# Attention of an audio tower on one core: scores computed a second time, key by query, instead of transposing the probabilities

## The chip, the core and the metric
One core of a Trainium2 chip runs the whole program. Its engines are TensorE (PE: matrix products into PSUM; PEld: its weight loads), VectorE (DVE), ScalarE (ACT), GpSimd (POOL) and SyncE (SP, which here only issues DMAs). Each works through its own instructions in order, and they wait for each other through semaphores. The time is that of the device, in microseconds, from three runs.

## The reference, cut to what matters
For each of 32 batches (B), with C = 626 frames of D = 128 features, H = 4 heads of 32:

```python
h = mdct(x)                                  # frames of 256 samples, hop 128: 626 x 128
x1 = layernorm(h)
# local attention: only the 5 largest scores of a row count
scores = Q1 @ K1.T / sqrt(32)                # per head, 626 x 626
kth    = top_k(scores, 5)[0][..., -1:]
local  = softmax(where(scores >= kth, scores, -inf)) @ V1  -> @ Wo1.T + bo1
# global attention, on the output of the local one
glob   = softmax(Q2 @ K2.T / sqrt(32)) @ V2                -> @ Wo2.T + bo2
h = h + layernorm(x1 + glob) * gamma + beta
# one expert's feed-forward per two batches
n = layernorm(layernorm(h)) ... x_attn = n @ attn_w.T + ...
y = gelu(x_attn @ fc1_w.T + b) @ fc2_w.T + b
out = h + gelu(y @ next_w.T + b)
```

All is float32. The scores need more than one rounded product: Q and K are each split into a rounded part "hi" and a rest "lo", and hi*hi + hi*lo + lo*hi is one product over 96 rows (`stack`, three times 32 rows) in the format fp32r.

## The kernel before
A software pipeline over batches. An iteration (a period) has two phases of 20 slots: phase X works on attention 1 of one batch, phase Y on attention 2 of the batch before. A slot is one tile of queries (128, the last 114) of one head.

In a slot TensorE makes the scores of tile k (query rows by 626 keys, L584 and L585) in one of two buffers `scores`; VectorE finds the eight largest (L812, phase X) or the maximum (L815, phase Y); ScalarE takes the exp (L726, or L731 in phase Y, which also sums the row); in phase X VectorE compares with the fifth largest, multiplies and sums in one pass (L828). Three slots later (`LAG`) TensorE transposes the probabilities of that tile in five pieces (L597), and VectorE and ScalarE copy them from PSUM to `probT` (L417). When the tiles of a half (384 or 242 queries) are turned, TensorE forms the weighted sums of the values, four heads in four strips of 32 columns (`values`, L608). The inverse of the row sums is made wide, spread by a product with the identity (`spread1`, `spread2`, L654) and multiplied in (L881).

Everything else is cut into "units" (`UNITS`: mdct, turn, q1, k1, v1, q2, k2, v2, wo2, turn_n, mix, up, down, next). A table gives each a slot; PE writes it to one of two `spare` banks, and the engine named in `TAKER` copies it away. `JOBS` places VectorE's statistics and inverses and ScalarE's two gelus, gelu_out in Y slot 13 and gelu_up in Y slot 15. GpSimd computes norms, residuals and the split into hi and lo (L1019, L1023). SP copies hi and lo into the stack with 24 DMAs per attention (L507). The order on each engine is the order of the code; there is no scheduler. Iterations -1 to 3 and the last five are written out, 26 run in a hardware loop (`Fori`, L479).

Of the kernel before, what the change touches and what calls it, by code (L numbers as in the profile page):

```python
# [7 lines left out]
F32 = mybir.dt.float32  # L31
# [5 lines left out]
P = 128  # L37
# [18 lines left out]
PROBS = 4  # L56
LAG = 3
LEAD = 1


def rows(t):

    return min(P, C - t * P)


class Iteration:

    def __init__(self, index, first=None):  # L70
        self.index, self.looped = index, first is not None
        self.like = first if self.looped else index

    def at(self, f):
        if not self.looped:
            return f(self.index)
        start, step = f(self.like), f(self.like + 1) - f(self.like)
        return self.index * step + (start - step * self.like)


class Plan:


    X, Y = 0, 1

# [5 lines left out]
            1: [("v1", 0, 0), ("v1", 0, 1)],  # L91
            2: [("k2", -1, 0), ("k2", -1, 1)],
            3: [("spread2", -2, 1), ("pv2", -2, 1)],
            8: [("wo2", -2, 0), ("wo2", -2, 1)],
            9: [("down", -3, 0)],
            10: [("down", -3, 1)],
            11: [("v2", -1, 0), ("v2", -1, 1)],
            12: [("turn", 1, 0), ("turn", 1, 1)],
            13: [("q1", 1, 0), ("q1", 1, 1)],
            14: [("spread1", 0, 0), ("pv1", 0, 0)],  # L100
        },
        Y: {
            0: [("k1", 1, 0)],
            1: [("k1", 1, 1), ("turn_n", -2, 0)],
            2: [("turn_n", -2, 1)],
            3: [("spread1", 0, 1), ("pv1", 0, 1)],
            8: [("mix", -2, 0), ("mix", -2, 1)],
            9: [("up", -2, 0), ("next", -3, 0), ("next", -3, 1)],
            10: [("up", -2, 1), ("up", -2, 2)],
            11: [("q2", 0, 0), ("q2", 0, 1)],  # L110
            12: [("up", -2, 3), ("up", -2, 4), ("up", -2, 5)],
            13: [("up", -2, 6), ("up", -2, 7)],
            14: [("spread2", -1, 0), ("pv2", -1, 0)],
# [3 lines left out]
    BLOCKS = ((0,), (1,), (2,), (3,), (4,))  # L117


    TAKER = {"q1": ("act", "act"), "k1": ("act", "act"), "q2": ("act", "act"), "k2": ("act", "act"),  # L120
             "v1": ("act", "act"), "v2": ("act", "act"), "mdct": ("act", "act"), "turn": ("dve", "act"),
             "turn_n": ("act", "dve"), "spread1": ("dve", "dve"), "spread2": ("act", "act"), "mix": ("dve", "act"),
             "up": ("dve", "dve", "dve", "dve", "dve", "dve", "dve", "act"), "down": ("act", "act"),
             "wo2": ("dve", "dve"), "next": ("act", "act")}

    COPIES = {X: [("act", "act"), ("dve", "act"), ("act", "act"), ("dve", "act")],
              Y: [("dve", "dve"), ("dve", "dve"), ("dve", "dve"), ("dve", "act")]}


    LATE = {"act": {"spread2": 2, "q2": 0}, "dve": {}}  # L130

    ORDER = {("pe", X): ("score", "turn", "units"),
             ("pe", Y): ("score", "turn", "units"),
             ("act", X): ("copies", "results", "jobs"),
             ("act", Y): ("copies", "results", "jobs"),
             ("dve", X): ("results", "copies", "jobs", "mask"),
             ("dve", Y): ("copies", "jobs", "results")}
# [3 lines left out]
            2: [("inverse2", -2, 1)],  # L141
            3: [("stats_h", 1, 0)],
            10: [("stats_hh", -2, 0)],
            12: [("inverse1", 0, 0)],
            16: [("stats_h2", -2, 0)]},
        Y: {
            2: [("inverse1", 0, 1)],
            13: [("gelu_out", -3, 0)],
            14: [("inverse2", -1, 0)],
            15: [("gelu_up", -2, 0)]},  # L150
    }

    def __init__(self, batches):
        self.batches = batches

        self.loop = (4, batches - 2)
# [6 lines left out]
    def phase_exists(self, j, phase):  # L163
        return 0 <= j - phase < self.batches

    def phases_before(self, j, phase=0):

        n = sum(self.phase_exists(i, q) for i in range(j) for q in (0, 1))
        return n + (phase == 1 and self.phase_exists(j, 0))

    def tile(self, it, phase, slot, lag=0):


        k, back = slot - lag, 0
        if k < 0:
            k += TILES
            phase, back = (0, 0) if phase == 1 else (1, 1)
        if not it.looped and not self.phase_exists(it.like - back, phase):
            return None
        return phase, -back - phase, k, back  # L180

    def number(self, it, tile):

        phase, _, k, back = tile
        return it.at(lambda j: TILES * self.phases_before(j - back, phase) + k)
# [4 lines left out]
    def taker(self, name, part):  # L190

        takers = self.TAKER.get(name, ("dve",))
        return takers[part % len(takers)]

    def results(self, it, phase, slot, engine):


        found = []
        for place in range(slot - len(self.BLOCKS) - 1, slot + 1):
            for n, u in enumerate(self.slot_units(it, phase, place)):  # L200
                last = len(self.BLOCKS) - 1 if u[0][:2] == "pv" else 0
# [897 lines left out]
```

## Time and profile before

| | us |
|---|---|
| median of 3 runs | 3254.63 (3251.82 to 3257.6) |
| the profiled execution: span | 3250.9 |
| around the span, to its own time (taken equal to the median) | 3.7 |
| PE busy | 2756.3 (85%) |
| PEld busy | 1914.8 (59%) |
| DVE busy | 2541.0 (78%) |
| ACT busy | 2059.2 (63%) |
| POOL busy | 1249.4 (38%) |
| mean granted clock of TensorE | 0.955 |

The span runs from the first to the last instruction. PE's busy time includes modelled ends of pipelined products, so that the distance from one start to the next is the better measure of what a group of products takes. The granted clock is a share of 2.4 GHz; TensorE runs at 2.4 or at 1.2 GHz, and a mean between is a mixture of the two.

### The profile page before, as it was taken

The page shows a single profiled execution, that of the slowest core. Times are in us where ns is not written, and L with a number is a line of the kernel's source. Part 1 is how long each engine was busy: PE and PEld are TensorE (multiplying, and loading weights), DVE is VectorE, ACT ScalarE, POOL GpSimd, SP SyncE. Part 2 cuts the span into 40 slices and gives each one's busy share as a digit, 9 for nine tenths or more (in the row PEclk, how much of TensorE's full clock was granted, in tenths as well). Part 3 has the DMA queues.
Part 4 walks back from the last instruction along what each step waited for, and adds up shares of the span by engine and source line. Part 5 has one row for each costly group of instructions (what it writes and reads, how often), then busy time and mean ns, then how long its engine had stood idle before and what let it go on. Part 6 is the DMA issues. An engine that isn't in the chain of part 4 may idle for free. (4 is left out here: it accounts for less than half of the span.)

```text
span 3250.9 us, 67737 instructions
## 1 busy us (share of the span) xinstructions
PE 2756.3 (85%) x18962; PEld 1914.8 (59%) x18962; DVE 2541.0 (78%) x5457; ACT 2059.2 (63%) x4636; POOL 1249.4 (38%) x2312
## 2 busy tenths in 40 slices
PE   4689888888888888888888889888889888889865
PEld 3455666566656566666566656566556556566543
DVE  3688888788788887888888788887888887888852
ACT  2566666666676666666666666666666666666642
POOL 2233344433344433344433344433344443334233
PEclk6899999999999999999999999999999999999987
DMA  2121332121332221232221332221232221232111
GB/s 66 47 76 49 83 83 66 59 67 55 82 82 66 59 70 52 82 82 66 61 69 52 82 82 66 63 71 48 82 82 66 68 74 50 73 82 79 31 49 33
DMA packets 118130, 215.99 MB, mean 66 GB/s; under 512 B 28016, under 2 KB 48048, under 8 KB 117936
## 3 DMA queue, kind: packets, MB, share of 16 engines
q1 hardware_dynamic: 117936, 214.12, 24.3%
q14 instruction: 160, 1.31, 0.1%
q8 instruction: 34, 0.56, 0.1%
HBM read 49.22 MB, written 31.23 MB: 25 GB/s over the span
## 5 line engine op out<-in xcount | busy, mean ns | idle before, releaser
L597 PE MATMUL turned<-ident,prob 128*128 128x128 f32 x6400 | 1027.4, 283 | 262.9 <-DVE probT L417 137.2
L597 PEld LDWEIGHTS turned<-ident,prob 128*128 128x128 f32 x6400 | 731.1, 144 | 471.1 <-ACT probT L417 243.7
L815 DVE TENSOR_REDUCE nbias<-scores 128x1 f32<-128x626 f32 (+1 forms) x640 | 515.4, 805 | 274.6 <-PE scores L585 274.4
L731 ACT ACTIVATE prob<-scores,nbias 128x626 f32<-128x626 f32 (+1 forms) x640 | 502.4, 785 | 350.9 <-DVE nbias L815 335.5
L812 DVE MAX8 top<-scores 128x8 f32<-128x626 f32 (+1 forms) x640 | 521.1, 815 | 231.2 <-PE scores L585 157.7
L584 PE MATMUL scores<-stack 96*128 96x314 f32 (+1 forms) x1280 | 560.5, 438 | 146.1 <-DMA stack<-hi 65.3
L417 DVE COPY probT<-turned 128x384 f32<-128x384 f32 (+3 forms) x1440 | 671.8, 494 | 3.5 <-PE turned L597 3.5
L828 DVE SCALAR_TENSOR_TENSOR prob<-scores,top,expd 128x626 f32<-128x626 f32 (+1 forms) x640 | 549.3, 858 | 43.6 <-ACT expd L726 43.5
L584 PEld LDWEIGHTS scores<-stack 96*128 96x128 f32 (+1 forms) x1280 | 244.1, 191 | 512.1 <-issue 241.8
L726 ACT ACTIVATE expd<-scores,nbias 128x626 f32<-128x626 f32 (+1 forms) x640 | 501.2, 783 | 20.8
L721 ACT ACTIVATE nbias<-top 128x1 f32<-128x1 f32 (+1 forms) x640 | 130.3, 204 | 566.0 <-DVE top L812 566.0
L608 PE MATMUL spare<-probT,val 128*32 128x384 f32 (+1 forms) x5120 | 471.6, 442 | 0.0
L933 POOL TENSOR_TENSOR part<-stat 128x5 f32<-128x5 f32 x96 | 19.6, 204 | 1058.0 <-DVE stat L867 1058.0
L417 ACT COPY probT<-turned 128x256 f32<-128x256 f32 (+3 forms) x1120 | 407.3, 396 | 7.8 <-PE turned L597 7.8
L585 PE MATMUL scores<-stack 96*128 96x312 f32 (+1 forms) x1280 | 399.1, 312 | 0.0
L585 PEld LDWEIGHTS scores<-stack 96*128 96x128 f32 (+1 forms) x1280 | 247.2, 193 | 17.0 <-issue 3.9
L1031 POOL TENSOR_TENSOR gz<-z,row 128x640 f32<-128x640 f32 x32 | 49.3, 1540 | 401.1 <-ACT z L463 401.1
L1023 POOL TENSOR_TENSOR lo<-lo,hi 128x626 fp32r<-128x626 f32 x128 | 191.8, 1519 | 0.0
L682 PE MATMUL spare<-xaT,expert 128*128 128x242 f32 (+1 forms) x512 | 165.0, 435 | 17.6 <-DVE gT L876 17.1
L608 PEld LDWEIGHTS spare<-probT,val 128*32 128x32 f32 x5120 | 102.6, 108 | 100.4 <-issue 75.6
L1019 POOL TENSOR_SCALAR hi<-lo 128x626 fp32r<-128x626 f32 x128 | 91.4, 721 | 172.9 <-ACT lo L740 170.4
L686 PE MATMUL spare<-gT,expert 128*128 128x242 f32 (+1 forms) x512 | 147.7, 432 | 4.2 <-ACT gT L754 3.0
(116 smaller groups left out, 3630.2 us busy)
## 6 DMA issues: line engine op xcount, KB each, us to landing
stack<-hi SPq DMA_DIRECT2D x1024, 78.2 KB, 2.1
stack<-lo SPq DMA_DIRECT2D x512, 78.2 KB, 2.1
spill<-hx SPq DMA_DIRECT2D x32, 640.0 KB, 3.0
hxp<-spill SPq DMA_DIRECT2D x32, 640.0 KB, 4.0
expert<-experts SPq DMA_DIRECT2D x32, 514.5 KB, 3.6
h_old<-h SPq DMA_DIRECT2D x32, 320.0 KB, 2.5
xt<-xT SPq DMA_DIRECT2D x32, 313.5 KB, 4.7
out<-gz SPq DMA_DIRECT2D x32, 256.0 KB
```

The source lines that it names most:

```text
L417: copy(probT[half][:, h, blocks[0]:blocks[1], at:at + m], src).then_inc(turned_free[part], 1)
L584: pe.matmul(scores[0:m, k % 2, S0:S1], q, kk[:, 0:N0], start=True, stop=True)
L585: pe.matmul(scores[0:m, k % 2, S1:S0 + C], q, kk[:, N0:C], start=True, stop=True).then_inc(scores_full, 1)
L597: mm = pe.transpose(turned[:, part, b * P:b * P + m], prob[0:m, k % PROBS, j * P:(j + 1) * P], ident[0:m, 0:m])
L608: mm = pe.matmul(spare[h * DK:(h + 1) * DK, bank, 0:n_c], v[:, j, h * DK:(h + 1) * DK], probT[part][:, h, j, :], start=(j == 0), stop=(j = ...
L682: mm = pe.matmul(o[:, 0:n_c], expert[:, k * P:(k + 1) * P], xaT[:, lo_c:lo_c + n_c], start=True, stop=True)
L726: act.activation(expd[0:m, k % 2, :], src, ACT.Exp, bias=bias).then_inc(exp_done, 1)
L731: act.activation(prob[0:m, k % PROBS, 0:C], src, ACT.Exp, bias=bias, accum_out=rsum[0:m, k:k + 1]).then_inc(probs_ready[k % 2], 1)
L812: dve.max(top[0:m, k % 2, :], src).then_inc(top_found, 1)
L815: dve.tensor_reduce(nbias[0:m, k % 2:k % 2 + 1], src, AX.X, ALU.max, negate=True).then_inc(bias_ready[1], 1)
L828: dve.scalar_tensor_tensor(prob[0:m, k % PROBS, 0:C], scores[0:m, k % 2, S0:S0 + C], top[0:m, k % 2, TOPK - 1:TOPK], expd[0:m, k % 2, :], ...
L1023: pool.tensor_tensor(lo[a][:, w, :], whole, hi[a][:, w, :].bitcast(F32), ALU.subtract).then_inc(split[a], 1)
```

## The change
The probabilities are no longer turned. The scores are computed twice. The first time, query by key as before, they serve only statistics: the eight largest (`top`) or the negative maximum (`most`) of each row. From these a limit per query and head is formed (`limits`): for attention 2 minus the maximum, for attention 1 minus the mean of the fifth and sixth largest, with a term for ties. Its hi and lo parts are turned by a product with the identity (units `rows1`, `rows2`), copied to `limit_row`, and sent by DMA as eight more rows into the query side of the stack (`send_limits`); the key side has ones and zeros there. The second product (`turn`), key by query, over 104 rows, thus gives score minus limit, already turned. Two heads at a time, ScalarE takes the exp of it straight from PSUM into `prob`, the operand of the weighted sums. For attention 1 VectorE then sets to zero what is below one (`mask`, in place). The row sums, now across partitions, are products with a matrix of ones (`sums`), again four heads in four strips; VectorE takes their reciprocals in pieces of 128 or 121 columns and multiplies (`finish`).

`scores` and `turned` have one buffer each of two banks; `product` and `total` are one bank each; `spare` keeps two. The stacks are doubled (a, b) by the parity of the batch, hi and lo are one each for both attentions; ScalarE rounds to hi from PSUM and VectorE forms lo, so GpSimd splits nothing any more. The second product of attention 1 runs in phase Y of the same iteration, that of attention 2 in phase X of the next. Both gelus stand in X slot 1. An output is ready two iterations later than before: 38 iterations in place of 36; the loop covers iterations 8 to 29, two in one pass.

The core of the diff:

```diff
-        scores = ctx.enter_context(nc.psum_tensor("scores", [P, 2, 1024], F32))
+        scores = ctx.enter_context(nc.psum_tensor("scores", [P, 1024], F32))
         turned = ctx.enter_context(nc.psum_tensor("turned", [P, 2, 512], F32))
+        product = ctx.enter_context(nc.psum_tensor("product", [P, 512], F32))
+        total = ctx.enter_context(nc.psum_tensor("total", [P, 512], F32))
...
+    S_OFF = (0, -1)
+    T_OFF = (-2, 0)
+    T_ATTN = (1, 0)
...
+    SUMS = ((6, 8, 10, 12, 14), (17, 19, 21, 22, 23))
+    VALUES = ((7, 9, 11, 13, 15), (18, 20, 21, 22, 23))
+    INVERSE = (((15, 0, 128), (15, 128, 128), (16, 256, 128)), ((24, 0, 121), (24, 121, 121)))
+    PRODUCT = (16, 25)
     JOBS = {
         X: {
...
+            1: [("gelus", -4, 0), ("limits2", -2, 1)],
+            3: [("stats_h", 1, 0)],
+            4: [("stats_hh", -3, 0)],
+            13: [("limits1", 0, 0)],
...
+            def turn(it, phase, k):
+                off, a = plan.T_OFF[phase], plan.T_ATTN[phase]
+                half, j, pair = k // 10, k % 10 // 2, k % 2
+                lo_c, n_c = HALF[half]
+                if k % 10 == 0:
+                    pe.wait_ge(limits_in[a][half], batch(it, off, 16, 16))
+                if it.looped or TILES * plan.t_before(it.like, phase) + k >= 1:
+                    pe.wait_ge(turned_free, t_number(it, phase, k))
+                m = rows(j)
+                both = stack[a][(it.parity + off) % 2]
+                for x in (0, 1):
+                    h = 2 * pair + x
+                    mm = pe.matmul(turned[0:m, x, 0:n_c], both[:, 1, h, j * P:j * P + m], both[:, 0, h, lo_c:lo_c + n_c],
+                                   start=True, stop=True)
+                mm.then_inc(turned_full, 1)
...
+            def sums(it, back, phase, half, j):
+                n_c, m = HALF[half][1], rows(j)
...
+                for h in range(H):
+                    mm = pe.matmul(total[h * DK:(h + 1) * DK, 0:n_c], ones[0:m, :], prob[0:m, j, h, 0:n_c],
+                                   start=(j == 0), stop=(j == NT - 1))
...
+                act.activation(prob[0:m, j, 2 * pair:2 * pair + 2, 0:n_c], turned[0:m, :, 0:n_c], ACT.Exp).then_inc(turned_free, 1)
...
+                dve.wait_ge(turned_free, t_number(it, 1, k + 1, back))
+                dve.scalar_tensor_tensor(here, here, KEPT, here, ALU.is_ge, ALU.mult).then_inc(masked, 1)
...
+                        one = dve.reciprocal(inverse[:, at:at + size], total[:, at:at + size])
```

On TensorE, in phase Y of a period in the loop, two neighbouring slots read as follows before (`turned` are the transposes, `spare` the units):

```order
L584 MATMUL scores<-stack2 128x314
L585 MATMUL scores<-stack2 128x312
L597 MATMUL turned<-ident,prob 128x128 x5
L682 MATMUL spare<-xaT,expert 128x384
L682 MATMUL spare<-xaT,expert 128x384
L584 MATMUL scores<-stack2 128x314
L585 MATMUL scores<-stack2 128x312
L597 MATMUL turned<-ident,prob 128x128 x5
```

and after (`stack2a` is a stack of attention 2, `stack1b` of attention 1, `total` the row sums, `product` the weighted sums):

```order
L560 MATMUL scores<-stack2a 128x314
L561 MATMUL scores<-stack2a 128x312
L575 MATMUL turned<-stack1b 128x242 x2
L607 MATMUL product<-prob,val1 32x384 x4
L672 MATMUL spare<-xaT,expert 128x384
L560 MATMUL scores<-stack2a 128x314
L561 MATMUL scores<-stack2a 128x312
L575 MATMUL turned<-stack1b 128x242 x2
L593 MATMUL total<-prob,ones 32x384 x4
```

Five transposes have become two products, and a group of sums stands in every second slot beside the weighted groups.

On ScalarE, after, X slots 1 to 3, with the two gelus of `gT` and `gz` between the exps:

```order
L711 ACTIVATE prob<-turned 128x768
L413 COPY xf<-spare 128x512
L729 ACT_TABLE_LOAD
L729 ACTIVATE gT<-gT 128x2504
L732 ACTIVATE gz<-gz 128x640
L711 ACT_TABLE_LOAD
L711 ACTIVATE prob<-turned 128x768
L413 COPY xf<-spare 114x128
```

Before, the two gelus stood two slots apart in phase Y, each between two table loads; two loads have gone.

On VectorE, after, X slots 3 to 5 (`inverse` and `total` belong to attention 1's second half):

```order
L779 MAX top<-scores 128x8
L859 BN_STATS stat<-hraw 128x6 x5
L779 MAX top<-scores 128x8
L842 RECIPROCAL inverse<-total 128x121 x2
L859 BN_STATS stat<-hh 128x6 x5
L779 MAX top<-scores 128x8
L847 TENSOR_TENSOR attnT1<-product,inverse 128x242
```

and before, X slots 3 to 5:

```order
L812 MAX top<-scores 128x8
L828 SCALAR_TENSOR_TENSOR prob,rsum<-scores,top,expd 128x626
L867 BN_STATS stat<-hraw 128x6 x5
L828 SCALAR_TENSOR_TENSOR prob,rsum<-scores,top,expd 128x626
L812 MAX top<-scores 128x8
```

The mask has moved to the other phase, and long reciprocals with the statistics of `hh` stand between two maxima.

## Rows read from the trace of the kernel before

**Rows 1.** Windows of one X and one Y phase (start:end, length, busy per engine); gelus.
```profile
1558.60:1611.00 52.40, 45.29 (x313) 31.39 (x309) 43.30 (x100) 32.41 (x82) 27.15 (x56) 0.97 0.22 56
1611.00:1656.70 45.70, 40.41 (x284) 28.49 (x284) 36.04 (x72) 32.09 (x66) 11.87 (x17) 0.96 0.30 83
...
1355.58 2.29 ACT L754 ACTIVATE gT<-gT 128x2504 f32<-128x2504 f32 x1
...
1550.18 2.29 ACT L754 ACTIVATE gT<-gT 128x2504 f32<-128x2504 f32 x1
```

**Rows 2.** Timeline of PE and PEld: start, length, engine, line, operation, tiles.
```profile
1549.58 0.40 PE L584 MATMUL scores<-stack 96*114 96x314 f32 x1
1549.82 0.31 PE L585 MATMUL scores<-stack 96*114 96x312 f32 x1
1549.97 0.71 PE L597 MATMUL turned<-ident,prob 128*128 128x128 f32 x5
1550.61 0.85 PE L608 MATMUL spare<-probT,val 128*32 128x384 f32 x8
1551.39 0.40 PE L584 MATMUL scores<-stack 96*114 96x314 f32 x1
...
1549.67 0.18 PEld L585 LDWEIGHTS scores<-stack 96*114 96x114 f32 x1
...
508.85 0.61 PE L608 MATMUL spare<-probT,val 128*32 128x242 f32 x8
509.39 0.41 PE L584 MATMUL scores<-stack 96*128 96x314 f32 x1
```

**Rows 3.** Timeline of PE: a unit of ten product records and the start behind it.
```profile
499.12 1.29 PE L648 MATMUL spare<-mat,x1T 128*128 128x128 f32 x10
500.17 0.39 PE L584 MATMUL scores<-stack 96*128 96x314 f32 x1
```

**Rows 4.** Groups by line and shape, VectorE: busy us, mean ns, idle before.
```profile
L828 DVE SCALAR_TENSOR_TENSOR prob<-scores,top,expd 128x626 f32<-128x626 f32 x512 | 439.4, 858 | 33.3 <-ACT expd L726 33.2
L812 DVE MAX8 top<-scores 128x8 f32<-128x626 f32 x512 | 417.1, 815 | 213.2 <-PE scores L585 140.9 <-issue 66.1
L815 DVE TENSOR_REDUCE nbias<-scores 128x1 f32<-128x626 f32 x512 | 411.8, 804 | 147.9 <-PE scores L585 147.7
L848 DVE RECIPROCAL rinv<-rsum 128x12 f32<-128x12 f32 x64 | 13.9, 218 | 0.0
L848 DVE RECIPROCAL rinv<-rsum 128x4 f32<-128x4 f32 x64 | 10.8, 168 | 0.0
```

**Rows 5.** Timeline of ACT and PE around the two gelus of an iteration.
```profile
1544.20 0.74 ACT L751 ACTIVATE gz<-gz 128x640 f32<-128x640 f32 x1
...
1548.89 1.28 ACT L754 ACT_TABLE_LOAD   x1
...
1554.71 0.40 PE L584 MATMUL scores<-stack 96*114 96x314 f32 x1 [1.45 <-ACT prob L731]
```

**Rows 6.** PE behind idle stretches; a window with the clock; a wait of DVE.
```profile
493.90 0.72 PE L597 MATMUL turned<-ident,prob 114*128 114x114 f32 x5 [3.23 <-DVE probT L417]
494.46 4.05 PE L627 MATMUL spare<-mat,xt 128*128 128x128 f32 x20
...
301.41 2.40 PE L627 MATMUL spare<-mat,xt 128*128 128x128 f32 x20
...
1563.30:1567.60 4.30, 4.30 (x25) 4.30 (x26) 3.26 (x8) 1.62 (x4) 0.00 (x0) 0.60 0.00 2
...
DVE top L812 <- issue: 66.1, 25, 2.8
```

**Rows 7.** SP's issues on the timeline; DMAs by name: KB each, median us to landing.
```profile
1525.45 4.96 SPq L507 DMA_DIRECT2D stack<-hi  x8
...
stack<-hi SPq DMA_DIRECT2D x1024, 78.2 KB, 2.1
```

**Rows 8.** Waits of PE: us in total, times, longest.
```profile
PE scores L584 <- DMA stack<-hi: 65.3, 31, 21.1
```

More of the change, by code:

```diff
@@ L102 @@
-        Y: {
[L103 to L113, printed above, removed]
-        },
-    }
@@ L117 @@
[L117 to L137, printed above, removed]
+            1: [("wo2", -3, 0)],
@@ L151 @@
     }
+    MASK_LAG = 2
     def __init__(self, batches):
         self.batches = batches
-        self.loop = (4, batches - 2)
+        self.loop = (8, batches - 2)
+        self.last = batches + 5
         self.unit_total = {}
@@ L190, in taker @@
     def taker(self, name, part):
-        takers = self.TAKER.get(name, ("dve",))
+        takers = self.TAKER[name]
         return takers[part % len(takers)]
     def results(self, it, phase, slot, engine):
[L198 to L201, printed above, removed]
-                if place + last + self.LATE[engine].get(u[0], LEAD) == slot:
-                    found.append((place, n, u))
-        return found
+        place, back, q = slot - self.LATE[engine], 0, phase
+        if place < 0:
+            place, back, q = place + TILES, 1 - phase, 1 - phase
+        return back, q, place
     def units_before(self, j, phase, slot, n):
@@ L473, in take, with qk_parts, qk_count, staged @@
             i.then_inc(spare_free[bank], 1)
+        def qk_parts(name, part):
+            a, w = int(name[-1]) - 1, int(name[0] == "k")
+            bias = ((fcol[:, 0:1], bk1), (fcol[:, 1:2], fcol[:, 2:3]))[a][w]
+            return a, w, bias, HALF[part]
+        def qk_count(it, off, w, part):
+            return batch(it, off, 4, 2 * w + part + 1)
+        def staged(engine, it, a, off, w, part):
+            other = off - 2 if a == 0 else off + 1
+            if part == 0 and (it.looped or 0 <= it.like + other < B):
+                engine.wait_ge(stacked[1 - a][w], batch(it, other, 192, 192))
         def iterations(engine, body):
-            for j in range(-1, plan.loop[0]):
+            first, end = plan.loop
+            for j in range(-1, first):
                 body(Iteration(j))
-            with engine.Fori(*plan.loop) as i:
-                body(Iteration(i, plan.loop[0]))
-            for j in range(plan.loop[1], B + 3):
+            with engine.Fori(first, end - 1, 2) as i:
+                body(Iteration(i, first))
+                body(Iteration(i + 1, first + 1))
+            for j in range(end, plan.last):
                 body(Iteration(j))
@@ new lines, in values @@
+            def values(it, back, phase, half, j):
+                a, off = plan.T_ATTN[phase], plan.T_OFF[phase]
+                n_c, m = HALF[half][1], rows(j)
+                if j == 0:
+                    if half == 0:
+                        done(pe, it, off - back, ("v" + "12"[a], 0), ("v" + "12"[a], 1))
+                    if it.looped or 2 * plan.t_before(it.like - back, phase) + half >= 1:
+                        pe.wait_ge(product_free, half_number(it, phase, half, back))
+                for h in range(H):
+                    mm = pe.matmul(product[h * DK:(h + 1) * DK, 0:n_c], val[a][0:m, j, h * DK:(h + 1) * DK], prob[0:m, j, h, 0:n_c],
+                                   start=(j == 0), stop=(j == NT - 1))
+                mm.then_inc(block_done, 1)
@@ L867, in job, with unit @@
                         dve.bn_stats(stat[:, s, t, :], buf[:, t, :]).then_inc(stats_part[s], 1)
-            def unit(it, phase, slot, n, u):
+                elif name.startswith("limits"):
+                    limits(it, off, int(name[-1]) - 1, part)
+            def unit(it, back, phase, slot, n, u):
                 name, off, part = u
```

683 lines of the change are left out of this document (345 added, 338 removed).

## The prediction
> **What bounds the kernel now.** I read the stretches of one period first, then single slots on the timeline, then the groups by line, and the waits last. A period (one iteration: phase X with the scores of attention 1, phase Y with those of attention 2, 20 slots each) takes 97.3 us: two of them lie between the gelus at 1355.58 and 1550.18 [rows 1]. Its X stretch is 52.4 us long and its Y stretch 45.7. In both TensorE (45.29, 40.41) and VectorE (43.30, 36.04) are near full and ScalarE is at two thirds [rows 1]. So no engine has a free phase, and a period is TensorE's work plus the stalls of a tight ring. "Busy" overstates TensorE, since each modelled end reaches past the next start. From start to start a smooth slot is 0.39 us of scores (1549.58 to 1549.97), 0.64 for five transposes, 0.78 for a weighted sum of 384 columns; one of 242 columns takes 0.54 (508.85 to 509.39) [rows 2]. A product of ten records of 128 columns takes 1.05 [rows 3].
>
> **TensorE's work, before and after.** Before: 40 slots x (0.39 + 0.58 for five transposes, which are cheaper next to full work) = 38.8; 20 weighted groups, ten of each size, 13.3; all other units about 23.8 (estimated by their columns from [rows 2, 3]). Sum 75.9, so about 21 us of a period are stalls.
> After: a slot has the same scores, 0.39, and in place of five transposes two products of 384 or of 242 columns. The nearest row is the score pair itself (314 and 312 columns, 0.39); with one more change of weights I take 0.46, bounds 0.39 and the transposes' 0.64. 40 x 0.85 = 34.0. The row sums, formerly an accumulator's by-product, become 20 groups of "ones" in four column strips, the same shape as the weighted groups: another 13.3, so 26.6. The spreading of the inverses (2.8) goes, the turning of the limits (2.2) comes: units 23.2. Sum **83.8**: the ten copies and 200 transposes that go save TensorE only 4.8, the sums cost 13.3.
> The Trainium skill (TensorE: Matmul & The Clock Gate, Part 3) says that a weight load runs under a running product only if it goes to other rows of the array. The load of 0.18 us at 1549.67 stands in the middle of the score product that began at 1549.58, on the same 96 rows [rows 2]; the trace disagrees. By that rule four exposed loads would make a slot's base 1.3 us instead of 0.85; it is a rival below.
>
> **The other engines' work.** VectorE loses the copies out of the turned tiles and gains ten reciprocals of 128 or 121 columns per period, eight roundings, 24 small ones for limits. Maximum 0.815, reduce 0.805 stay. The mask reads 768 or 484 elements instead of 626 at 0.858: 1.0 and 0.7. Reciprocals: 12 columns 0.218, 4 columns 0.168, so 6.25 ns a column: 0.94 for 128. From the other side, a pass at the reduce's 1.3 ns a column would be about 0.3. I take 0.94: same operation [rows 4]. Sum about 70 per period. ScalarE: 40 exps (by the gelus' 0.83 ns an element [rows 5] about 0.85 for 768, 0.61 for 484; I take 0.9 and 0.65), all unit results, one gelu block: about 56. Neither sets the period by its sum; what counts is where they stand, because the rings get shorter: **one** score buffer and **one** turned buffer where there were two, and PE runs in order. Scores k+1 can start only when maximum k is done: 0.55 from start to modelled end [rows 2], 0.81 [rows 4] and about 0.1 of handovers, 1.5 us per slot at least.
>
> **The stalls after, place by place.**
> 1. *The gelu block, X slot 1.* Both gelus now stand together between exp 1 and exp 2: table 1.28, 2.29, 0.74 (from 1544.20), table 1.28 = 5.6 us [rows 5], behind wo2's copy. Turn 3 waits for exp 2. Counted from the end of slot 1: copy 0.7, block 5.6, exp 0.9 = 7.2; PE is at turn 3 after slot 2 (2.1) and its scores (0.4). Stall 4.7; queued behind turn 3 on PE are two groups of each sum, the limits' turning and scores 4, so VectorE starves too and nothing catches up. wo2's second copy waits behind the block as well, and with it GpSimd's chain to turn_n, which I cost at nothing: about 31 us of GpSimd's work ends far ahead of Y1, and the last 10 us by Y7, one slot before turn_n. Before, the longer gelu hole of 4.9 us ends in a PE wait of only 1.45, since ScalarE had slots in hand [rows 5].
> 2. *Clock.* After 3.23 us of idle the 20 products of the MDCT took 4.05, and 2.40 in a batch outside the loop [rows 6]; in the 4.3 us after another edge the mean granted clock is 0.60, most of them at 1.2 instead of 2.4 GHz [rows 6]. I charge 1.3 behind the hole.
> 3. *VectorE's heaps.* X4: maximum, two reciprocals, five statistics = 0.8 + 1.8 + 1.4 = 4.0 where PE has 0.85 of work in each of X4 and X5: 2.9 more than the two slots' PE work and ring. X15 and X16 (three reciprocals, rounding, product: 5.5 against 3.7 plus one slot's slack): 1.1. Y4 and Y5, with masks: 2.0. Y15 and Y16: 6.2 against 3.6: 1.9. Y1: 0.3. Sum 8.2; with reciprocals at 0.3 it is about 2.
> 4. *Slots shorter than the ring* (X16 to X19, Y0, Y5, Y16): 0.9.
> 5. *Limits for Y0.* SP sends q1's twelve stack pieces, 0.62 us each (eight in 4.96), only after the rounding in X15, then the limits, which land 2.1 later [rows 7]: 1.9 + 7.5 + 0.6 + 2.1 = 12.1 after X15 starts; PE wants them at about 10.4. I charge 1.5, bounds 0 and 3. Behind the limits only k1's twelve pieces queue, with 13 slots of cover. Four limit DMAs come, the 48 stack pieces stay; two stack copies per attention keep them off the readers.
> Sum 16.6, period **100.4** without a loop's edge.
>
> **The edge and the ends.** VectorE waits 2.64 us (66.1 over 25) for its own instructions at the loop's back edge [rows 6], and about 2.5 of it shows. So the period before is 94.8 without the edge, and 26 edges cost 65; after, two batches share a pass, 11 passes, 27: 38 saved. 61 phases, 30.5 periods, are full in both. Outside them six lone phases of about 33 (one ring of 1.5 to 1.6 us) replace three of 48, but the two stack waits at start and end, 21.1 the longest [rows 8], lose cover to them: together +13.
> Total: 3254.6 (the profiled span 3250.9 plus 3.7 around it, equal to the median of the runs) + 30.5 x (100.4 - 94.8) = 171, - 38, + 13: **3400 us**.
>
> **Rivals.**
> A, *the heaps melt* (not slower): reciprocals of long rows at 0.3, limits in time (0.3). Period 83.8 + 6.0 + 2 + 0.9 + 0.3 = 93.0; -55 - 38 + 13 = 3175. For it: four- and twelve-column rows say little of a stream. Against: they differ by 50 ns for eight columns. It decides below a period of 95.6. Chance 0.15.
> B, *the hole is hidden as before*: 1.45 instead of 4.7 + 1.3, period 95.8: 3260. Against: one turned buffer. Chance 0.12.
> C, *the holes add up*: the reciprocals at 1.3 us and the clock down behind X4 and Y4 too: +7 per period, 3613. For it: PE has 0.85 of work in slots of 2 to 4 us. Chance 0.15.
> D, *weight loads exposed*: + 40 x 0.43, +17 per period: 3925. Against: the load at 1549.67. Chance 0.03.
> My forecast, 3320 to 3500: 0.55.
>
> **How the numbers follow.** A measurement of this kernel tells about 0.2% (6.5 us) from no change. Faster: A, half of B, a little of the forecast's lower tail: 0.22; within 0.2%: 0.04; slower: 0.74. The range takes in B and most of C and cuts A's centre off: 3200 to 3570.
>
> **What would show it.** In the profile after: a PE wait of 4 to 5 us on the turned tile behind the gelus once per period; reciprocals of 0.9 us; PE waits on VectorE's maximum at X5, X6, Y5, Y16; groups of ones 0.54 and 0.78 apart; a granted clock below 0.95; lone phases of about 33 us. Reciprocals near 0.3, or a gelu wait under 2 us, would prove me wrong, and so would a slot base above 1 us.

## The result, and the profile after

The changed kernel takes **3656.57 us** (median of four runs, 3649.53 to 3666.46) against 3254.01 (3251.82 to 3257.6): a ratio of 1.1245, interval 1.1223 to 1.1267. It is slower, as forecast, but by 403 us where 145 were forecast, and the range ended at 3570. The forecast missed.

Of the page of after, the span and the busy time with its share of it, and the mean granted clock:

```profile
span 3652.1 us, 62532 instructions
PE 3033.5 (83%) x20242; PEld 1791.5 (49%) x20242; DVE 2117.7 (58%) x3889; ACT 1599.7 (44%) x2622; POOL 1053.7 (29%) x2059
...
core 0: 3652.1 us, clock 0.865
```

VectorE, ScalarE and GpSimd all have less to do than before and stand idle more. TensorE's busy time rose, though it has hardly more to do (83.3 us a period against some 82.6, worked out under e1), because it ran slower: the mean granted clock went from 0.955 to 0.865. As each stretch is at 2.4 or at 1.2 GHz, 2 x (1 - 0.865) x 3652 = 986 us ran at the low level, against 2 x 0.045 x 3251 = 293 before.

Two neighbouring phases after, a phase X and, in the second row, the phase Y before it (columns as in [rows 1]: stretch, length, PE, PEld, DVE, ACT, POOL busy, granted clock, DMA share, GB/s), and three short stretches of stalls in the same phases:

```profile
2039.00:2097.20 58.20, 48.32 (x330) 29.10 (x328) 29.50 (x60) 28.76 (x45) 19.61 (x38) 0.88 0.33 85
1988.50:2039.00 50.50, 43.24 (x306) 25.30 (x306) 36.88 (x62) 21.40 (x37) 13.55 (x26) 0.90 0.16 40
...
2047.30:2052.00 4.70, 0.59 (x4) 0.33 (x3) 1.78 (x6) 4.66 (x5) 0.00 (x0) 0.78 0.01 2
2052.00:2056.20 4.20, 3.50 (x23) 1.65 (x23) 0.00 (x0) 1.61 (x3) 3.23 (x4) 0.50 0.00 0
2061.20:2065.20 4.00, 3.96 (x14) 1.99 (x15) 1.11 (x2) 0.81 (x1) 4.00 (x6) 0.50 0.00 0
```

X grew from 52.4 to 58.2 and Y from 45.7 to 50.5 [rows 1]. The last two rows are what was priced too low: behind the gelus, and again behind VectorE's heap at X5, TensorE is busy at a clock of 0.50. The timeline of PE shows the same places (start, length, operation with its tiles; in brackets the idle time ahead of it and what ended it):

```profile
1992.46 1.01 PE L575 MATMUL turned<-stack1a 104*128 104x384 f32 x2 [3.45 <-DMA stack1a<-limit_row]
...
2052.70 1.01 PE L575 MATMUL turned<-stack2b 104*128 104x384 f32 x2 [4.81 <-ACT prob L711]
2053.64 1.03 PE L593 MATMUL total<-prob,ones 114*32 114x242 f32 x8
2054.44 1.03 PE L607 MATMUL product<-prob,val 114*32 114x242 f32 x8
2055.25 1.01 PE L638 MATMUL spare<-ident,limit 128*8 128x128 f32 x4
2056.19 0.63 PE L560 MATMUL scores<-stack1b 96*128 96x314 f32 x1
...
2061.24 0.63 PE L560 MATMUL scores<-stack1b 96*128 96x314 f32 x1 [2.30 <-DVE top L779]
2062.70 1.51 PE L593 MATMUL total<-prob,ones 128*32 128x384 f32 x8
2064.14 2.45 PE L646 MATMUL spare<-attnT,wf 128*128 128x384 f32 x4
```

Three stalls stand here, on the limits' transfer (3.45), on the exp behind the gelus (4.81) and on the maximum (2.30). The group of sums behind the second takes 0.80 from start to start (2053.64 to 2054.44), where 0.54 was forecast [rows 2], and the one behind the third 1.44 (2062.70 to 2064.14) in place of 0.78.

Summed over all periods that run in a steady state (22 of them, from PE's idle times and the clock's records), a period is **109.5 us**. PE is idle for 16.0 of it. For 27.8 the clock is at its low level, and in some 24 of these PE is not idle; half of that, 12 us, is the most that the slow clock can cost.

### The profile page after: what moved, and what is told of

Its sections match the earlier page's. It is cut to its first block and busy times, and to the rows that moved or that the text cites. A ratio compares the mean times of both kernels' runs of the same rounds, so it can differ in the third digit from the quotient of the medians.

```text
span 3652.1 us, 62532 instructions
## 1 busy us (share of the span) xinstructions
PE 3033.5 (83%) x20242; PEld 1791.5 (49%) x20242; DVE 2117.7 (58%) x3889; ACT 1599.7 (44%) x2622; POOL 1053.7 (29%) x2059
## 5 line engine op out<-in xcount | busy, mean ns | idle before, releaser
L711 ACT ACTIVATE prob<-turned 128x768 f32<-128x768 f32 (+3 forms) x1280 | 888.0, 694 | 863.4 <-PE turned L575 831.1
L782 DVE TENSOR_REDUCE most<-scores 128x1 f32<-128x626 f32 (+1 forms) x640 | 513.2, 802 | 428.9 <-PE scores L561 423.6
L593 PE MATMUL total<-prob,ones 128*32 128x384 f32 (+2 forms) x5120 | 537.8, 496 | 25.0 <-DVE inverse L842 23.3
L830 DVE SCALAR_TENSOR_TENSOR prob<-prob 128x768 f32<-128x768 f32 (+3 forms) x640 | 531.4, 831 | 15.7 <-ACT prob L711 15.7
L607 PE MATMUL product<-prob,val 128*32 128x384 f32 (+2 forms) x5120 | 522.2, 484 | 0.0
L842 DVE RECIPROCAL inverse<-total 128x128 f32<-128x128 f32 (+1 forms) x320 | 280.1, 910 | 49.2 <-PE total L593 49.2
L575 PE MATMUL turned<-stack2b 104*128 104x384 f32 (+3 forms) x640 | 167.1, 346 | 77.1 <-ACT prob L711 76.7
L575 PE MATMUL turned<-stack2a 104*128 104x384 f32 (+3 forms) x640 | 166.4, 344 | 74.8 <-ACT prob L711 74.6
L575 PE MATMUL turned<-stack1a 104*128 104x384 f32 (+3 forms) x640 | 168.6, 349 | 51.3 <-DMA stack1a<-limit_row 45.8
L575 PE MATMUL turned<-stack1b 104*128 104x384 f32 (+3 forms) x640 | 167.8, 348 | 38.4 <-DMA stack1b<-limit_row 37.3
```

The costliest lines, as they stand in the source:

```text
L575: mm = pe.matmul(turned[0:m, x, 0:n_c], both[:, 1, h, j * P:j * P + m], both[:, 0, h, lo_c:lo_c + n_c], start=True, stop=True)
L593: mm = pe.matmul(total[h * DK:(h + 1) * DK, 0:n_c], ones[0:m, :], prob[0:m, j, h, 0:n_c], start=(j == 0), stop=(j == NT - 1))
L607: mm = pe.matmul(product[h * DK:(h + 1) * DK, 0:n_c], val[a][0:m, j, h * DK:(h + 1) * DK], prob[0:m, j, h, 0:n_c], start=(j == 0), stop=(j ...
L711: act.activation(prob[0:m, j, 2 * pair:2 * pair + 2, 0:n_c], turned[0:m, :, 0:n_c], ACT.Exp).then_inc(turned_free, 1)
L782: dve.tensor_reduce(most[0:m, k:k + 1], src, AX.X, ALU.max, negate=True).then_inc(scores_free, 1)
L830: dve.scalar_tensor_tensor(here, here, KEPT, here, ALU.is_ge, ALU.mult).then_inc(masked, 1)
```

## The experiments

The theory after this profile: **the stalls are about as forecast, and the rest is the clock**, which falls behind every stall and makes the full work after it slow. Its rivals: the idle time itself was underestimated; TensorE's work was; or the lost time sits in one place, the gelus or the limits, and would go with it. All times below are medians of four runs (five for e6 and e7), the clock is that of the profiled execution; the kernel before took 3246.9 to 3249.6 us on the chips of e1 to e10.

| run | edit | us | ratio to before, interval | clock |
|---|---|---|---|---|
| after | | 3656.57 | 1.1245 (1.1223 to 1.1267) | 0.865 |
| e1 | products that fill the stalls | 3426.09 | 1.0543 (1.0523 to 1.0563) | 0.967 |
| e2 | limits sent first | 3521.82 | 1.0843 (1.0825 to 1.0861) | 0.880 |
| e3 | gelus one slot earlier | 3495.58 | 1.0766 (1.0744 to 1.0789) | 0.895 |
| e4 | VectorE's heaps spread | 3633.81 | 1.1198 (1.1179 to 1.1216) | 0.865 |
| e5 | e2 and e3 | 3337.01 | 1.0287 (1.0262 to 1.0311) | 0.925 |
| e6 | e5 and seven fillers | 3237.23 | 0.9963 (0.995 to 0.9977) | 0.962 |
| e7 | e6 and heaps partly spread | 3199.66 | 0.9851 (0.9837 to 0.9864) | 0.964 |
| e8 | e6, 16 of 20 groups of sums left out | 3132.26 | 0.9633 (0.9601 to 0.9665) | 0.929 |
| e9 | before, with five fillers | 3204.65 | 0.9862 (0.9846 to 0.9879) | 0.969 |
| e10 | e5, reciprocals replaced | 3133.34 | 0.9634 (0.9618 to 0.965) | 0.952 |

### e1: the stalls filled with work that nobody reads

```diff
+            WARM = {(0, 3): (0, 7), (1, 0): (0, 3), (0, 6): (2, 0), (1, 6): (2, 0), (1, 17): (1, 0), (1, 18): (1, 0), (0, 17): (1, 0)}
+
+            def warm(it, phase, slot, n):
...
+                for _ in range(n):
+                    pe.matmul(spare[:, bank, 0:384], ident[:], mat[:, 0:3, :], start=True, stop=True)
...
                         if plan.t_tile(it, phase, slot):
+                            warm(it, phase, slot, ahead[1])
                             turn(it, phase, slot)
```

The table gives (phase, slot) and how many products stand ahead of the scores and ahead of `turn`: 17 a period, into the `spare` bank of the next unit.

> The changed kernel with 18 products that nobody reads put on TensorE ahead of the places where it stands idle (seven of 384 columns ahead of turn 3 in X, three ahead of turn 0 in Y, two ahead of the scores of slot 6 in either phase, one ahead of X17, Y17, Y18). They take no wait away. Theory 1 (the period is 8 us longer than forecast because TensorE works at 1.2 GHz behind each of its stalls, some 28 us of a period): the low stretches shrink to under 10 us of a period, the period falls from 109.5 to 102 to 104, the time from 3657 to about 3450. Rival (the groups of products themselves cost more than the rows of before showed, whatever the clock): no gain, 3657 or up to 1 per cent more for the added work.

Measured: 3426.09, **230 us less with more work on TensorE**. The two phases, and the slot behind the gelus, of e1 (columns as above):

```profile
1920.80:1974.50 53.70, 50.31 (x349) 30.56 (x347) 29.50 (x60) 28.63 (x45) 19.60 (x38) 1.00 0.35 93
1875.10:1920.80 45.70, 43.58 (x319) 26.00 (x320) 37.26 (x62) 21.38 (x37) 14.02 (x26) 1.00 0.16 42
...
1929.59 4.68 PE L694 MATMUL spare<-mat,ident 128*128 128x384 f32 x14
1934.56 0.61 PE L575 MATMUL turned<-stack2b 104*128 104x384 f32 x2 [0.30 <-ACT prob L726]
1935.11 0.62 PE L593 MATMUL total<-prob,ones 114*32 114x242 f32 x8
1935.54 0.59 PE L607 MATMUL product<-prob,val 114*32 114x242 f32 x8
...
1936.46 0.41 PE L560 MATMUL scores<-stack1b 96*128 96x314 f32 x1
```

The same instructions from `turned` to the next scores take 1.90 us here (1934.56 to 1936.46) and 3.49 after (2052.70 to 2056.19). Nothing else differs there: the hole is as long as it was, it is only filled. The clock is 1.00 in both phases. Over the steady periods X is 54.0 and Y 47.0, sum 101.0. That gives the split that the prediction needed. Seven fillers take 4.68 with a modelled end, so about 0.65 each, 17 of them 11. (The expectation counts 18; 17 stood in the kernel.) Of the 101.0, PE is idle for 6.7, so its real work is 101.0 - 6.7 - 11 = **83.3**, where 83.8 was forecast. After, then, 109.5 = 83.3 of work + 16.0 idle + **10.2 of clock**. Both rivals about sizes fall: idle and work are right, and the clock is the gap.

The kernel before can be taken apart in the same way, which sets one reading of the prediction right. Over 24 of its periods in the loop a period is 97.2 us, with 12.1 of idle time and 5.0 at the low level, worth at most 2.5. That leaves some 82.6 for TensorE's work, where the prediction put 75.9 and 21 of stalls; e9 gives 82.6 by the same sum (95.4 - 8.9 idle - 0.6 of clock - 3.3 for five fillers). So of the 12.3 us by which a period grew, work is 0.7 (an estimate, as 83.3 and 82.6 are), idle time 3.9 and the clock 7.7 or more.

### e2: the limits sent ahead of the stack pieces

```diff
-                    send_stack(it, 0, 0, 1)
                 if plan.has(it, 0):
                     send_limits(it, 0, 0, 0)
                 if plan.has(it, 1):
+                    send_stack(it, 0, 0, 1)
                     send_stack(it, 0, 1, 1)
```

> Only SP's order: the limits of attention 1's first half are sent ahead of q1's twelve stack pieces, not behind them. The wait of 2.7 us ahead of Y's first turn goes. Theory 1: with it goes the low stretch behind it (5.5 us in Y0 and Y1), so 2.7 plus about 2.5 per period, 3657 to about 3500. Rival: only the wait goes, 2.7 or less per period, about 3575.

Measured: 3521.82, 135 us less. SP's queue after, ahead of phase Y, shows the cause (start, length, the tile that is sent, count):

```profile
1980.68 4.96 SPq L473 DMA_DIRECT2D stack1b<-hi  x8
1985.68 3.73 SPq L473 DMA_DIRECT2D stack1b<-lo  x4
1989.61 0.77 SPq L481 DMA_DIRECT2D stack1a<-limit_row  x1
```

Twelve issues stand ahead of the limits, as the prediction had it. They begin 2.05 us after X15's start (1980.68 behind 1978.63; 1.9 forecast) but take 8.9 us here and not 7.5 (1980.68 to 1989.61), since one of the four issues of `lo` took 1.8 us and not 0.6; why is not shown. Over all periods the median is 8.0. From the limits' issue to the product that waited for them it is 2.85 (2.7 forecast). And PE at the start of phase Y in e2:

```profile
1916.93 0.39 PE L560 MATMUL scores<-stack2b 96*128 96x314 f32 x1 [0.35 <-DVE top L779]
1917.15 0.31 PE L561 MATMUL scores<-stack2b 96*128 96x312 f32 x1
1917.30 0.51 PE L575 MATMUL turned<-stack1a 104*128 104x384 f32 x2
1917.74 0.62 PE L607 MATMUL product<-prob,val 128*32 128x242 f32 x8
```

The product on `stack1a` follows the scores at once (1917.30 behind 1917.15), where after waited 3.45 us for `limit_row`. Over all steady periods of e2 slot Y0 falls from 4.59 to 1.59 and Y1 from 4.62 to 3.25, although only the wait in Y0 was removed: a mean of 2.4 us of idle time on the limits cost 4.4. The difference, 1.4 in Y1 and 0.6 in Y0, is the clock behind one wait.

### e3: the gelus one slot earlier

```diff
-            1: [("gelus", -4, 0), ("limits2", -2, 1)],
+            0: [("gelus", -4, 0)],
+            1: [("limits2", -2, 1)],
...
-             "v1": ("act",), "v2": ("act",), "mdct": ("act",), "turn": ("act",), "turn_n": ("act",),
+             "v1": ("act",), "v2": ("act",), "mdct": ("dve",), "turn": ("act",), "turn_n": ("act",),
```

The block then stands beside the slots in which PE has the long MDCT unit, and VectorE takes the MDCT's result, since ScalarE is in the block.

> The gelu block of ScalarE moves from X slot 1 (behind wo2's copy) to X slot 0 (right behind exp 0), and VectorE copies the MDCT's result instead of ScalarE; slots 0 and 1 hold 7 us of TensorE's work. The wait of 4.8 us ahead of turn 3 shrinks to about 1. Theory 1: the low stretch behind it (X3 to X4, perhaps to X7) goes too, 6 to 9 us per period, 3657 to about 3430. Rival: 3.8 per period alone, about 3540.

Measured: 3495.58, 161 us less, some 65 less than expected. ScalarE's block is unchanged in length, and PE's wait behind it is nearly gone. From e3, PE and then ScalarE:

```profile
1964.56 1.15 PE L659 MATMUL spare<-mat,attnT 128*128 128x128 f32 x8 [0.38 <-DVE hraw L391]
1966.94 0.61 PE L576 MATMUL turned<-stack2b 104*128 104x384 f32 x2 [0.94 <-ACT prob L712]
...
1960.56 1.28 ACT L730 ACT_TABLE_LOAD   x1
1961.85 2.29 ACT L730 ACTIVATE gT<-gT 128x2504 f32<-128x2504 f32 x1
1964.05 0.72 ACT L733 ACTIVATE gz<-gz 128x640 f32<-128x640 f32 x1
1964.78 1.28 ACT L712 ACT_TABLE_LOAD   x1
```

4.81 of idle time became 0.38 and 0.94 at two places. The clock stayed low in X6 for 3.86 us a period, behind VectorE's heap, as after (4.54). That was the part of the expectation that missed: the gelus were not what lowered it there. The wait for the limits in Y0 also grew by 0.3 us a period (2.4 to 2.7), which took back some of the gain.

### e4: VectorE's heaps spread

```diff
-    SUMS = ((6, 8, 10, 12, 14), (17, 19, 21, 22, 23))
-    VALUES = ((7, 9, 11, 13, 15), (18, 20, 21, 22, 23))
-    INVERSE = (((15, 0, 128), (15, 128, 128), (16, 256, 128)), ((24, 0, 121), (24, 121, 121)))
-    PRODUCT = (16, 25)
+    SUMS = ((6, 8, 10, 12, 14), (18, 19, 21, 22, 23))
+    VALUES = ((7, 9, 11, 13, 15), (19, 20, 21, 22, 23))
+    INVERSE = (((15, 0, 128), (16, 128, 128), (17, 256, 128)), ((24, 0, 121), (25, 121, 121)))
+    PRODUCT = (17, 25)
...
-            4: [("stats_hh", -3, 0)],
+            6: [("stats_hh", -3, 0)],
```

> VectorE's heaps are spread: the five reciprocals of a half stand in slots 15, 16, 17 and 24, 25 instead of 15, 15, 16 and 24, 24, the statistics of hh go from X4 to X6, the sums of the second half begin one slot later. TensorE's idle at X5, Y5, X16, Y16 and Y17 (6.5 us of a period) falls to about 3. Theory 1: with part of the low stretches behind it, 5 to 7 us per period, about 3470. Rival: 3.5 per period, about 3550. Should the stalls only move to the next slot, nothing.

Measured: 3633.81, 23 us less, next to nothing. The idle time moved. In X5 it fell from 2.00 to 0.39 a period, but X18 got 1.24, Y6 1.15 and Y18 0.72, so that it summed to 14.8 in place of 16.0. The clock's low time stayed at 28.1. The third case of the expectation came out, stalls that only move. A finer cut of the same work in a ring with one buffer here chose which slot waits.

### e5: e2 and e3 together

> The limits sent first and the gelus moved to X slot 0, together, without added products. The two alone took 135 and 161 us off 3657. Theory 1 (each stall costs itself and the half-clock stretch behind it, and the places are independent): they add, 3657 - 296 = about 3360, with a mean clock of 0.91. Rival (one stall takes over what another gives back): clearly less than the sum, 3420 or more.

Measured: 3337.01, 320 us less than after, where the two alone gave 135 and 161, sum 296. The two stalls cost nearly independently of each other; of the 24 us above the sum, some 10 are the wait for the limits that e3 alone had lengthened and e2 takes away. The last rival falls too: neither place holds the lost time by itself, and 90 us above the kernel before remain with both gone. A period is 98.8, with 10.5 idle and 12.9 at the low clock.

### e6: e5 with seven fillers

```diff
+            WARM = {(0, 6): (2, 0), (1, 6): (2, 0), (1, 17): (1, 0), (1, 18): (1, 0), (0, 17): (1, 0)}
```

> The same with seven added products that nobody reads, two ahead of the scores of slot 6 in either phase, one ahead of X17, Y17 and Y18. Theory 1: with the clock up everywhere the period is TensorE's 84 us and some 10 of stalls, 94.5, the time about 3225, just under the kernel before. Rival (the short low stretches left cost nothing): the same as without them.

Measured: 3237.23, 100 us less than e5, ratio 0.9963. The low time in a period fell from 12.9 to 1.9 us and the period from 98.8 to 95.4.

### e7: e6 with part of e4

```diff
-    INVERSE = (((15, 0, 128), (15, 128, 128), (16, 256, 128)), ((24, 0, 121), (24, 121, 121)))
+    INVERSE = (((15, 0, 128), (15, 128, 128), (16, 256, 128)), ((24, 0, 121), (25, 121, 121)))
...
-            4: [("stats_hh", -3, 0)],
+            6: [("stats_hh", -3, 0)],
```

> As the one before, and the second half's two reciprocals stand in slots 24 and 25, the statistics of hh in X6 and not X4. Spreading helped by only 23 us when the clock was low; if VectorE's heaps at X4 and Y4 still set those slots, X5 loses 1.6 us and Y stays, about 3180; if they only move, as the run with all of them spread showed, no change.

Measured: **3199.66**, ratio 0.9851 (0.9837 to 0.9864), below the kernel before and 38 us below e6; about 3180 was expected. X5 lost 1.46 us of a period, and what Y5 lost (0.77) came back in Y6 with a new wait of 1.2. From its page, and a stretch of one period:

```profile
PE 2870.1 (90%) x20680; PEld 1745.5 (55%) x20680; DVE 2165.8 (68%) x3953; ACT 1573.0 (49%) x2558; POOL 1074.2 (34%) x2059
...
1800.00:1894.20 94.20, 87.17 (x644) 53.87 (x642) 67.18 (x122) 48.95 (x80) 32.99 (x62) 0.98 0.28 73
```

TensorE now fills 87 of 94.2 us. PE executes more than after (x20680 against x20242) and is busy for 163 us less.

### e8: what the sums cost

e6, with the first four of each five groups of sums left out (16 of 20 in a period). The last one reads a constant (`many`), so the output is not the reference's.

```diff
             def sums(it, back, phase, half, j):
...
+                if j < NT - 1:
+                    return
                 for h in range(H):
-                    mm = pe.matmul(total[h * DK:(h + 1) * DK, 0:n_c], ones[0:m, :], prob[0:m, j, h, 0:n_c],
-                                   start=(j == 0), stop=(j == NT - 1))
+                    mm = pe.matmul(total[h * DK:(h + 1) * DK, 0:n_c], ones[0:m, :], many[0:m, 0:n_c],
+                                   start=True, stop=True)
```

> The warm version with both moves, with the row sums left out but for one group per half (which reads a constant, so that the inverse is tiny and the output is not the reference's): 16 of the 20 groups of sums in a period go, 16 x 0.66 = 10.6 us of TensorE's work. Theory (TensorE's own work sets most slots, as the forecast had it): 6 to 9 us per period, since some slots fall onto the ring of scores and maximum at 1.5 to 1.7 us; the time falls by 200 to 270. Rival (the rings set the slots and the sums lie beside them): under 100.

Measured: 3132.26, 105 us less than e6, where 200 or more were expected. Some 10.6 us of TensorE's work went from a period (16 groups of 0.54 or 0.78) and only 3.9 of its length. PE's idle time rose by 3.4 (7.4 to 10.8) and the low time by 5.7 (1.9 to 7.6), worth at most 2.9. One slot of e8, up to the start of the next:

```profile
1769.27 0.61 PE L562 MATMUL scores<-stack1b 96*128 96x314 f32 x1
1769.71 0.31 PE L563 MATMUL scores<-stack1b 96*128 96x312 f32 x1
1769.86 0.39 PE L577 MATMUL turned<-stack2b 104*128 104x242 f32 x2
1770.09 1.80 PE L680 MATMUL spare<-gT,expert 128*128 128x242 f32 x8
1771.55 0.48 PE L562 MATMUL scores<-stack1b 96*128 96x314 f32 x1
```

A smooth slot of scores, turn and one unit is 2.3 us and still bound by its work. Others gave nothing: X17 and X19 lost a group each and kept their length (2.25 and 1.66 us), with 0.5 us more of idle time in each. The sums are thus partly cover for the ring, and less than half of their duration is time. The gain stands at the rival's end (under 100) and far from the theory's.

### e9: the same fillers in the kernel before

```diff
                             elif tile:
+                                if phase == X and slot == 1 and work == "turn" and it.looped:
...
+                                    for _ in range(5):
+                                        pe.matmul(spare[:, bank, 0:384], ident[:], mat[:, 0:3, :], start=True, stop=True)
                                 (score if work == "score" else turn)(it, tile)
```

> The kernel before, with five products of 384 columns that nobody reads in every pass of the loop, ahead of the turn of X slot 1, where TensorE stands idle for 3.3 us behind the loop's back edge and then works 3.5 us at 1.2 GHz. Theory 1 (a stall of over 3 us costs the half-clock stretch behind it, here too): 1.3 to 1.5 us in each of 26 passes, 34 to 39 us, 3247 to about 3210. It also says how much of the 230 us that added products gave the changed kernel is owed to the change: the rest. Rival (half speed costs little here, as TensorE has slack): no change within 0.3 per cent.

Measured: 3204.65, 45 us less than before on the same chip (3249.55); 34 to 39 were expected. The fillers and the MDCT behind them in e9:

```profile
1540.67 3.39 PE L712 MATMUL spare<-mat,ident 128*128 128x384 f32 x10
...
1544.56 2.40 PE L627 MATMUL spare<-mat,xt 128*128 128x128 f32 x20
```

The MDCT takes 2.40 and no longer 4.05. So the kernel before paid for its own edge stall of 3.23 [rows 6] in the same coin, and **e7's gain over before can't be credited to the second scores**: with fillers at this one place, before is within 0.2% of it.

Not every short wait has such a price. Before, at the end of a phase Y, PE waits, and a window over both waits:

```profile
1645.89 0.44 PE L597 MATMUL turned<-ident,prob 128*128 128x128 f32 x2 [1.52 <-ACT probT L417]
...
1652.84 0.40 PE L584 MATMUL scores<-stack 96*114 96x314 f32 x1 [1.44 <-ACT prob L731]
...
1643.00:1656.70 13.70, 10.67 (x86) 6.14 (x84) 9.72 (x19) 12.19 (x20) 1.54 (x1) 1.00 0.30 95
```

Behind waits of 1.52 and 1.44 us the clock stays at 1.00. In after, the wait of 1.92 at Y5 is followed by 4.5 us at the low level. Which short waits lower the clock, no run here settles.

### e10: what the reciprocals cost

e5, with each reciprocal replaced by a pass of the same shape that writes a constant, so the output is not the reference's.

```diff
-                        one = dve.reciprocal(inverse[:, at:at + size], total[:, at:at + size])
+                        one = dve.tensor_scalar(inverse[:, at:at + size], total[:, at:at + size], 0.0, 1.0e-32, ALU.mult, ALU.add)
```

> The version with the limits first and the gelus in X slot 0, without added products (3337), its ten reciprocals per period replaced by passes of the same shape that write a constant, so that the output is not the reference's: about 0.25 us instead of 0.91, 6.6 us less of VectorE's work in the slots 4, 15 and 16. Theory (VectorE's heaps make the stalls at X5, Y5, Y16 and Y17, 6 us with X16, and the low clock behind them, 13 us of a period at 1.2 GHz): 5 us of idle and 3 to 4 of half speed go, 240 to 280 us in all, about 3075. Rival (the ring of scores and maximum sets these slots whatever VectorE has to do): under 60.

Measured: 3133.34, 204 us less than e5; 240 to 280 were expected. VectorE by line and form (count, then busy us and mean ns of one, then idle us ahead of them), first after, then e10:

```profile
L830 DVE SCALAR_TENSOR_TENSOR prob<-prob 128x768 f32<-128x768 f32 x256 | 262.5, 1025 | 12.2 <-ACT prob L711 12.2
L842 DVE RECIPROCAL inverse<-total 128x128 f32<-128x128 f32 x192 | 172.8, 928 | 32.3 <-PE total L593 32.3
L830 DVE SCALAR_TENSOR_TENSOR prob<-prob 128x484 f32<-128x484 f32 x256 | 167.0, 653 | 1.9 <-ACT prob L711 1.9
L842 DVE RECIPROCAL inverse<-total 128x121 f32<-128x121 f32 x128 | 107.4, 881 | 16.9 <-PE total L593 16.9
```

```profile
L843 DVE TENSOR_SCALAR inverse<-total 128x128 f32<-128x128 f32 x192 | 48.5, 281 | 33.7 <-PE total L594 33.7
L843 DVE TENSOR_SCALAR inverse<-total 128x121 f32<-128x121 f32 x128 | 29.6, 273 | 18.0 <-PE total L594 18.0
```

0.93 became 0.28, ten times a period, 6.3 us of VectorE's work, and the period fell by 6.4, from 98.8 to 92.4. VectorE is busy for 64% of the span of e5, and yet each us taken from it counted in full. The reason is in the split: 2.6 less idle time and 8.8 less at the low clock (12.9 to 4.1), worth up to 4.4. The reciprocals stand in heaps, and most heaps were a stall with the clock's price behind it. Beside e4 this says more: the same operations spread over other slots saved 23 us (38 in e7), made cheaper they saved 204. What counted was their sum in the ring, far more than their places.

## Why the forecast was wrong

The direction was right and the range was left at its upper end. By its own steps:

| step, us per period | forecast | measured |
|---|---|---|
| TensorE's work | 83.8 | 83.3 (from e1) |
| 1, gelu hole, X3 | 4.7 | 4.81 |
| 3, heap at X4 and X5 | 2.9 | 2.53 |
| 3, heap at X15 and X16 (measured with X17 and X18) | 1.1 | 1.28 |
| 3, heap at Y4 and Y5 | 2.0 | 1.92 |
| 3, heap at Y15 and Y16 | 1.9 | 1.82 |
| 3, Y1, and 4, short slots (what the other rows do not hold) | 1.2 | 0.37 |
| 5, limits, Y0 (2.4 on the limits, 0.3 on the maximum) | 1.5 | 2.70 |
| the loop's edge (11 times 2.5 over 30.5 periods) | 0.9 | 0.54 (X0) |
| **2, clock** | **1.3** | **10.2** |
| period | 101.3 | 109.5 |

The ends are also as forecast: 3656.6 - 30.5 x 109.5 = 317 us against 311 (3400 less 30.5 x 100.4 and less 27 for edges). That is luck. The six lone phases took 32 to 44 us, 234 in all and not 6 x 33 = 198, and the 61 full phases took 3279 us (172.3 to 3450.9 in the trace) and not 61 x 54.75 = 3340, mostly because the first of them, 41.0, 43.9, 44.3 and 47.8, are shorter than the steady ones.

- **The step that failed is stall 2, "Clock".** It charged 1.3 us behind the one long hole. Measured, the clock costs 10.2 a period: 5.4 us at the low level in X3, at the gelus, but also 6.5 in X5 and X6, 5.5 in Y0 and Y1, 4.5 in Y6 to Y8 and 3.0 in Y18 and Y19, behind stalls of 1.1 to 2.7 us. The difference, 8.9 x 30.5 = 271 us, is more than the 257 us by which the forecast fell short; the other errors come to -14 together. The row that carried the price was in hand: after 3.23 us of idle the MDCT took 4.05 and not 2.40 [rows 6], 1.65 lost by one stall. The forecast took it at one place of the list of stalls that it had itself drawn up. At five of them (X3, X5, Y0, Y5, Y16) it would have been 8.3 (an estimate), near the 10.2. e1 shows it by itself: 17 useless products, nothing else changed, 230 us.
- The Trainium skill speaks to this (TensorE: Matmul & The Clock Gate, Part 1, the section "A second HAM failure mode: psum-queue depth-cycling", HAM being its name for the clock gate): a TensorE that falls idle for short times again and again loses throughput by being throttled and warmed up anew. The trace agrees, at 10.2 us in 109.5, and e1 alone won back 230 of 3657 us.
- **The limits** (stall 5) were charged at 1.5 with bounds 0 and 3; the wait on them measured 2.4 in the mean. e2 confirms place and cause; the terms that were too small are the twelve issues, 8.0 us in the median and not 7.5, and in small part the others: 2.05 + 8.0 + 2.85 = 12.9 where 12.1 was forecast, against 10.4 at which PE wants them. (The forecast's own terms gave 1.7, and 1.5 was charged.)
- **TensorE's work** agrees at 83.3 against 83.8, in part by luck. The prediction's reading of the kernel before was off by 6.7 us (75.9 against some 82.6), so the change added not 7.9 but some 0.7. After, `turn` was priced 3.2 too high (next point), and other terms as much as 2.7 too low; which of them is open.
- **Gelu hole, heaps, masks, reciprocals** were right in place and near in size. The wait on the exp behind the gelus was 4.81 (forecast 4.7); reciprocals 0.93 and 0.88 (0.94), masks 1.025 and 0.653 (1.0 and 0.7), exps of 768 elements 0.81 (0.9); groups of sums 0.54 and 0.78 apart at the high clock. The two products of `turn` over 242 columns take 0.32 from start to start (2087.70 to 2088.02, below the lower bound of 0.39), those over 384 columns 0.44 in e2 (1917.30 to 1917.74); their mean 0.38 stands against the 0.46 taken. A smooth slot of after:

```profile
2087.24 0.48 PE L560 MATMUL scores<-stack1b 96*128 96x314 f32 x1
2087.56 0.30 PE L561 MATMUL scores<-stack1b 96*128 96x312 f32 x1
2087.70 0.39 PE L575 MATMUL turned<-stack2b 104*128 104x242 f32 x2
2088.02 0.85 PE L607 MATMUL product<-prob,val 114*32 114x384 f32 x8
2088.69 0.82 PE L638 MATMUL spare<-ident,limit 128*8 128x128 f32 x6
```

- **The rivals.** A (heaps melt) falls on the reciprocals; e10, which makes them cheap, shows what it would have been: A's mechanism is worth 204 us on top of e5. B (hole hidden) falls on the 4.81 wait; e3 shows that a slot would have hidden most of it. D (weight loads exposed, 1.3 us a slot) falls on the same slot, 0.78 from the scores' start to the weighted sum's (2087.24 to 2088.02). C, "the clock down behind X4 and Y4 too", had the right mechanism in half of it, at 0.15, and was nearest with 3613. That nearness is in part luck: its other half, dearer reciprocals, did not come, and its clock was counted at two heaps more and not at Y0 and Y16.

## What to carry to other kernels

List TensorE's stalls and charge them twice: once for the idle time, and once for the work behind it that runs at half speed until the clock is back. Here the second was 10.2 us for 16.0 of the first. It fell on stalls of 1 to 3 us too, though not on all: before, waits of 1.52 and 1.44 us cost nothing more. So the second charge is a bound for each short stall, and a forecast that leans on it needs a range. Where a stall cannot be removed, products that nobody reads are nearly free in it and won 230 us after and 45 before.

Before comparing two designs, take this price out of both. By the best versions here (3199.66 and 3204.65) computing the scores twice and turning the probabilities are equal, though the first had several edits and the second only its fillers, so which design can be made faster is open. What separated the two kernels by 403 us was waits and the clock behind them, 11.6 of the 12.3 us by which a period grew.

In a ring with one buffer an engine's low busy share says nothing of what its operations cost: VectorE was 64% busy, and making its ten reciprocals cheaper was worth 204 us, while moving them to other slots was worth 23 and 38.

## What was not expected of the hardware

- TensorE was granted 1.2 GHz behind waits of 1.1 to 2.7 us (Y16 and Y17, Y5, X5, Y0), and not only behind one of over 3 us as at the loop's edge before [rows 6]; but not behind waits of 1.52 and 1.44 us before.
- Reciprocals cost 928 ns for 128 columns and 881 for 121, while a multiply and add over the same 128 took 281: the operation itself is over three times as dear.
- Removing TensorE's work can lower its clock. e8 left out 10.6 us a period, its mean clock fell from 0.962 to 0.929, and more than half of the gain was given back in idle time and slow work.
